# Two layer norms computed inside the graph convolutions' stage, with their row scales applied straight to layer 0's sums

## The chip, the cores and the metric

The kernel runs on one core of a Trainium2 chip. The metric is the device time of one launch in microseconds (us); three runs of the kernel before gave 3291.71, 3295.49 and 3296.66 us, with a median of 3295.49 us. The engines are named as the profile names them: PE is the matrix engine (TensorE), DVE is VectorE, ACT is ScalarE, POOL is GpSimd and SP is SyncE. A suffix Q (PEq, SPq) means the sequencer of that engine, which issues instructions and DMAs.

## The reference, cut to what matters

The network has four graph layers over 3125 nodes of 256 features and 50000 edges, each followed by a residual and a layer norm. The change touches the two norms on either side of layer 1:

```python
x = _layernorm(x + L0(x, ...))          # L0: relational message passing
x = _layernorm(x + L1(x, edge_index, w1, b1, w2, b2))

def _layernorm(x, eps=1e-05):           # over the 256 features of a node
    m = mean(x); v = var(x)
    return (x - m) / sqrt(v + eps)

def L1(x):                              # two graph convolutions, self loops added
    h = relu(conv(x, w1, b1))           # 256 -> 300
    return conv(h, w2, b2)              # 300 -> 256

def conv(x, w, b):
    deg  = segment_sum(ones, dst)
    dinv = rsqrt(deg)
    return segment_sum((x @ w)[src] * dinv[src] * dinv[dst], dst) + b
```

So a convolution is: scale every row by its own dinv, multiply with the matrix of edge counts (3125 x 3125), scale the resulting rows by dinv.

## The kernel before

Nodes lie in 26 windows of 128 (the 128 partitions); NL = 25 of them hold real nodes. `st.x` holds the features, 128 x 26*256 f32. `st.acc` holds, per window, 512 f32 words: layer 0 sums its result and x into the first 256, and its column 256 holds the number of incoming edges. The program is a chain of stages. Each stage is a block with its own semaphores, and between two stages all engines meet at a barrier, after which the semaphores of the stage are cleared.

The stages in question are, in this order:

1. `layer0_edges`, whose last work leaves the sums in `acc` and the bf16 edge counts in DRAM (`adjacency_table`, 25 slabs of 128 x 3200).
2. `layer_norm("ln0_")`, all on DVE but one square root. It takes the statistics of 26 windows out of `acc` (`bn_stats`, L695), seven small operations for mean and variance (L699 to L705), a square root on ACT (L736), a reciprocal (L707), and then one `tensor_scalar` per window, (acc - mean) * rstd, into `st.x` (L717). Both loops run as two rounds of 13 windows.
3. `layer1_convolutions`. DVE first makes degree and dinv (L1195 to L1198). Then the rows are scaled by dinv and cut into three bf16 parts (`take_first_apart`): DVE computes `whole = x * dinv` (L1209), ACT rounds it to the high part (L1315), DVE subtracts (L1214), ACT rounds the middle part (L1318), DVE subtracts once more (L1219). The parts of the first convolution lie in `acc` (`first_parts`, over layer 0's sums), those of the second in the SBUF tensor `counts` (`second_parts`), which otherwise is used only by the fp32 variant. PE runs 50 output windows, "conv n": n = 0 to 24 for the first convolution, 25 to 49 for the second. Each multiplies 25 blocks of edge counts, loaded by SP three slabs ahead, with the parts: per block one matmul of 512 columns (L1386) and one of 256 (L1387), at the last block L1389 and L1390. Convs 0 and 1 go together, block by block, right behind the parts as these are made. From conv 2 on, PE puts the transposition, w1 and w2 of window n-2 between the thirds of a conv. ACT (L1309) and DVE (`add_y`, L1224) take a finished first convolution out of PSUM; conv n waits for the y of window n-2. Ahead of the first `add_y`, DVE adds the bias b2 to the whole of `st.x` in one instruction (`shift_x`, L1204). DVE takes the w2 result apart (`take_second_apart`, L1231 to L1239). In convs 25 to 49 DVE adds the two halves of the sum to x with two operations (L1255, L1258) and writes the result to `acc`; conv n waits for the result of conv n-2, since they share a PSUM bank.
4. `layer_norm("ln1_")`, the same code as stage 2, from `acc` to `st.x`.
5. `layer2_tables`, which reads `st.x`.

The order of work within an engine is the order in which it is written; only the semaphores tie the engines together. Each stage has a second variant in fp32 (`fp32_rows`, `fp32_counts`, `fp32_program`) for graphs with high counts, chosen by a flag on the device (`heavy_flag`). It does not run with these inputs.

Of the kernel before, what the change touches and what calls it, by code (L numbers as in the profile page):

```python
# [24 lines left out]
ACT = mybir.ActivationFunctionType  # L25
# [1083 lines left out]
def layer1_convolutions(nc, st, ins):  # L1109
# [3 lines left out]

    KC = D // P
    KEPT, PIECES = 3, 5
    PIECE = NL // PIECES
# [3 lines left out]
    with ExitStack() as ctx:  # L1122
        phase_end(nc, ctx)

        def sb(name, shape, dt=F32):
            return ctx.enter_context(nc.sbuf_tensor("l1_" + name, shape, dt))
# [4 lines left out]
        def sem(name):  # L1131
# [2 lines left out]
        w1, w2, b1, b2 = sb("w1", [P, KC, HID1]), sb("w2", [HR, HC, D]), sb("b1", [HR, HC]), sb("b2", [P, D])  # L1134
        counts = sb("counts", [P, KEPT, NL, P])
        std = sb("std", [P, NW])
        y, y_t, z_t = sb("y", [P, 2, D]), sb("y_t", [P, 2, KC, P]), sb("z_t", [HR, 2, HC, P])
        few_counts = sb("few_counts", [P, SLOTS, NL, P], BF16)
        whole, rest = sb("whole", [P, SCRATCH, D]), sb("rest", [P, SCRATCH, D])
# [6 lines left out]
             "back_set", "out_set", "shifted"))  # L1146
        whole_set, high_set, rest_set, mid_set, parts_set, half_y_set, back_read, cut, half_out_set = (sem(n) for n in (
            "whole_set", "high_set", "rest_set", "mid_set", "parts_set", "half_y_set", "back_read", "cut", "half_out_set"))
        block = ctx.enter_context(nc.Block())
        acc = st.acc[:].rearrange("p (w f) -> p w f", w=NW)  # L1150
        first_parts = st.acc[:].bitcast(BF16).rearrange("p (w f) -> p w f", w=NW)
        second_parts = counts[:].rearrange("p s b d -> p (s b d)").bitcast(BF16).rearrange("p (b f) -> p b f", b=NL)

        @block.sync
        def _(sp):
# [35 lines left out]

        @block.vector
        def _(dve):
            def row_factors():
# [4 lines left out]
                dve.wait_ge(chain, 3)  # L1199

            def shift_x():
                dve.wait_ge(loaded, 64)
                x = st.x[:].rearrange("p (w f) -> p w f", w=NW)
                dve.tensor_tensor(x, x, b2[:].unsqueeze(1).broadcast_to([P, NW, D]), ALU.add).then_inc(shifted, 1)  # L1204
# [36 lines left out]
            def bf16_parts():  # L1241
                take_first_apart()
                shift_x()
                add_y(0)
                add_y(1)
                for w in range(NL):
                    take_second_apart(w)
                    if w + 2 < NL:
                        add_y(w + 2)
                dve.wait_ge(shifted, 1)  # L1250
                dve.tensor_copy(acc[:, NL:NW, 0:D], st.x[:].rearrange("p (w f) -> p w f", w=NW)[:, NL:NW, :])
                for w in range(NL):
                    dve.wait_ge(conv_sum, NL + w + 1)
                    here, bank = st.acc[:, WIDE * w:WIDE * w + D], summed[(NL + w) % 2]
                    dve.scalar_tensor_tensor(out=here, in0=bank[:, 0:D], scalar=st.dinv[:, w:w + 1],  # L1255
                                             in1=st.x[:, D * w:D * (w + 1)], op0=ALU.mult, op1=ALU.add).then_inc(half_out_set, 1)
                    dve.wait_ge(half_out_set, w + 1)
                    dve.scalar_tensor_tensor(out=here, in0=bank[:, D:2 * D], scalar=st.dinv[:, w:w + 1], in1=here,  # L1258
                                             op0=ALU.mult, op1=ALU.add).then_inc(out_set, 1)

            def fp32_rows():
                for w in range(NL):
# [8 lines left out]
                dve.wait_ge(shifted, 1)  # L1271
                dve.tensor_copy(acc[:, NL:NW, 0:D], st.x[:].rearrange("p (w f) -> p w f", w=NW)[:, NL:NW, :])
                for w in range(NL):
                    dve.wait_ge(conv_sum, NL + w + 1)
                    dve.scalar_tensor_tensor(out=st.acc[:, WIDE * w:WIDE * w + D], in0=summed[(NL + w) % 2][:, 0:D],
                                             scalar=st.dinv[:, w:w + 1], in1=st.x[:, D * w:D * (w + 1)],
                                             op0=ALU.mult, op1=ALU.add).then_inc(out_set, 1)

            heavy = heavy_flag(nc, dve, st)
            row_factors()  # L1280
            with dve.If(heavy < 1):
                bf16_parts()
            with dve.If(heavy > 0):
                fp32_rows()
            dve.wait_ge(out_set, NL)

        @block.scalar
        def _(act):
# [49 lines left out]
            act.activation(std[:], st.degree[:], ACT.Sqrt).then_inc(rooted, 1)  # L1338
            act.wait_ge(chain, 3)
            with act.If(heavy < 1):  # L1340
                bf16_parts()
            with act.If(heavy > 0):
                fp32_rows()

        @block.tensor
        def _(pe):
# [1755 lines left out]
def build(nc, ins, out):  # L3102
    with ExitStack() as ctx:
        st = State()

        def sb(name, shape, dt=F32):
            return ctx.enter_context(nc.sbuf_tensor(name, shape, dt))
# [44 lines left out]
        with ExitStack() as most:  # L3152
# [71 lines left out]
```

## Time and profile before

| what | value |
|---|---|
| runs | 3291.71, 3295.49, 3296.66 us; median 3295.49 |
| profiled execution | 3291.28 us, of which the span from first to last instruction is 3289.8 us |
| granted PE clock, mean | 0.837 |
| busy share of PE, DVE, ACT, POOL | 77%, 54%, 29%, 38% |
| first layer norm | DVE from 955.13 us on, next stage's first DVE operation at 975.74 us |
| convolutions' stage | 975.74 to 1472.69 us |
| second layer norm | 1474.26 to 1493.80 us, next stage's first instruction at 1494.72 us |

The page of the profile gives the chain of work that ended last only for the end of the program, where a third layer norm stands, so what bounds this stretch has to be read from the timeline. In a timeline row the numbers are start and length in us, then engine, line, operation, output and inputs; the bracket at the end tells how long the engine had been idle and what ended the wait. A row with x13 is thirteen instructions in a row; the length is then from the first one's start to the last one's end. Successive instructions of one engine overlap a little: the profiled duration of one is longer than the distance between two starts.

### The profile page before, as it was taken

What the parts mean: (1) busy time and instruction counts of PE and PEld (TensorE: products, weight loads), DVE (VectorE), ACT (ScalarE), POOL (GpSimd) and SP (SyncE); (2) the same over time, 40 slices, a digit from 0 to 9 for tenths busy, and PEclk for the clock granted to TensorE, in tenths of its full rate; (3) what the DMA queues carried; (4) which work ended last, traced back from release to release, by engine and by line L of the source; (5) the groups of instructions that cost most, each with busy time, mean ns of one, the idle gap of its engine ahead of it and who ended that gap; (6) DMA issues with size and microseconds to landing.
All of it is one profiled execution on the core that took longest, in us unless ns stands there. A gap on an engine that the chain in (4) does not pass through costs nothing. (4 is left out here: it accounts for less than half of the span.)

```text
span 3289.8 us, 53353 instructions
## 1 busy us (share of the span) xinstructions
PE 2532.3 (77%) x11674; PEld 1234.3 (38%) x11675; DVE 1762.3 (54%) x4730; ACT 939.9 (29%) x2011; POOL 1257.8 (38%) x1243
## 2 busy tenths in 40 slices
PE   5999866766649999987699999989959936544440
PEld 2444322222215666653233333358842203222220
DVE  3444477777774121112288888844437766544447
ACT  1222155555532110002255555532310002111101
POOL 0000077777720000001167777721118006777750
PEclk9999977777769999998899999999979965555555
DMA  4333544444432222322588888820027523333321
GB/s 140 163 163 163 208 129 143 142 128 140 139 108 74 71 81 81 100 71 105 174 261 263 263 263 263 263 83 1 1 64 215 130 71 112 93 98 99 98 82 39
DMA packets 190141, 434.65 MB, mean 132 GB/s; under 512 B 50557, under 2 KB 90500, under 8 KB 186517
## 3 DMA queue, kind: packets, MB, share of 16 engines
q0 software_dynamic: 69056, 205.60, 21.3%
q1 hardware_dynamic: 109684, 163.93, 15.9%
q10 hardware_dynamic: 11104, 61.94, 4.6%
q8 instruction: 92, 1.51, 0.2%
q14 instruction: 205, 1.67, 0.2%
HBM read 332.09 MB, written 99.25 MB: 131 GB/s over the span
## 5 line engine op out<-in xcount | busy, mean ns | idle before, releaser
L1660 POOL DMA_INDIRECT l2e_from_src<-message_src_table,src x392 | 379.5, 968 | 275.9 <-POOLq L1656 104.7
L823 POOL DMA_INDIRECT l_ring<-relation_table,src_type x392 | 393.0, 1003 | 130.0 <-issue 77.5
L1834 PE MATMUL l2e_edge_sum<-l2e_w_mix,l2e_mix 128*128 128x512 f32 x776 | 361.1, 608 | 27.3 <-DVE l2e_mix L1699 25.7
L408 PE MATMUL rel_pair<-rel_weights,rel_x_t 128*128 128x512 f32 x832 | 360.3, 596 | 21.8 <-DMA rel_x_t<-in_x_t 21.8
L2617 POOL DMA_INDIRECT l3a_near_ring<-attention_table,src x196 | 212.9, 1086 | 304.9 <-PE l3a_bank L2777 181.2
L1669 ACT ACTIVATE l2e_hidden<-l2e_hidden 128x512 f32<-128x512 f32 x392 | 242.2, 630 | 251.7 <-DVE l2e_hidden L1740 234.1
L1740 DVE TENSOR_TENSOR l2e_hidden<-l2e_edge_sum,l2e_from_src 128x512 f32<-128x512 f32 x392 | 256.4, 687 | 10.2 <-PE l2e_edge_sum L1834 4.4
L408 PEld LDWEIGHTS rel_pair<-rel_weights,rel_x_t 128*128 128x128 f32 x832 | 159.1, 191 | 222.3 <-issue 222.3
L1386 PE MATMUL l_summed<-acc,l_few_counts 128*128 128x512 bf16 x600 | 203.5, 385 | 40.0 <-DVE acc L1219 31.3
L1834 PEld LDWEIGHTS l2e_edge_sum<-l2e_w_mix,l2e_mix 128*128 128x128 f32 x776 | 140.5, 191 | 249.1 <-issue 158.8
L1531 POOL MEMSET acc<- 128x13312 f32 x1 | 11.2, 11192 | 558.8 <-POOLq L650 558.8
L2617 POOL DMA_INDIRECT acc<-attention_table,src x168 | 188.3, 1121 | 51.2 <-issue 51.2
L860 ACT ACTIVATE l_rows<-l_ring,weight 128x256 f32<-128x256 f32 x392 | 175.7, 499 | 85.4 <-DMA l_ring<-relation_table,src_type 84.9
L993 DVE TENSOR_SCALAR l_dst_hot<-iota_h,l_keys 128x400 bf16<-128x400 f16 x588 | 197.2, 335 | 0.0
L1386 PE MATMUL l_summed<-l_counts,l_few_counts 128*128 128x512 bf16 x600 | 196.6, 379 | 0.0
L2777 PE MATMUL l3a_bank<-l3a_slots,l3a_fold 128*128 128x264 f32 x196 | 121.2, 722 | 90.4 <-ACT l3a_slots L2664 51.0
L1387 PE MATMUL l_summed<-acc,l_few_counts 128*128 128x256 bf16 x600 | 165.5, 276 | 0.0
L1387 PE MATMUL l_summed<-l_counts,l_few_counts 128*128 128x256 bf16 x600 | 163.5, 273 | 0.0
L991 DVE TENSOR_SCALAR l_src_hot<-iota_h,l_keys 128x128 bf16<-128x128 f16 x588 | 148.5, 253 | 0.0
L819 POOL MEMSET l_rows<- 128x8 f32 x1 | 0.1, 114 | 368.3 <-POOLq L3075 368.3
L437 ACT ACTIVATE acc<-rel_pair 128x512 f32<-128x512 f32 x104 | 62.1, 597 | 254.8 <-PE rel_pair L408 254.6
L902 PE MATMUL l_counted<-l_dst_hot,l_src_hot 128*128 128x400 bf16 x196 | 72.7, 417 | 80.4 <-DVE l_dst_hot L993 55.5
(423 smaller groups left out, 4257.7 us busy)
## 6 DMA issues: line engine op xcount, KB each, us to landing
relation_table<-acc ACTq DMA_DIRECT2D x26, 2048.0 KB, 6.5
l_few_counts<-adjacency_table SPq DMA_DIRECT2D x50, 416.0 KB, 3.3
adjacency_table<-l_counts SPq DMA_DIRECT2D x25, 800.0 KB
l_few_counts<-adjacency_table SPq DMA_DIRECT2D x50, 384.0 KB, 3.9
l3a_row_bytes<-edge_byte_table SPq DMA_DIRECT2D x98, 192.0 KB, 3.5
l2e_dst_all<-dst_by_group_table SPq DMA_DIRECT2D x98, 128.0 KB
l2e_mix<-in_edge_attr_t SPq DMA_DIRECT2D x98, 128.0 KB
l2e_w_mix<-message_dst_table SPq DMA_DIRECT2D x98, 128.0 KB
```

Of the source, the lines that this page charges most:

```text
L408: last = pe.matmul(banks[b][:], x_t[:, h, k, :], st.rel_weights[:, b, :, k, :], start=(k == 0), stop=(k == KC - 1))
L823: pool.indirect_dma_start(ring[:, t % RING, :], None, st.rel_rows, bass.IndirectOffsetOnAxis(ap=st.src_type[:, t:t + 1], axis=0)).then_inc ...
L860: act.activation(rows[:, k, 0:D], ring[:, k, :], ACT.Copy, scale=st.weight[:, bass.ds(g * GROUP + k % GROUP, 1)]).then_inc(scaled, 1)
L991: dve.tensor_scalar(src_hot[:, slot, v, :], st.iota_h[:, 0:P], keys[:, u // TURN, u % TURN, h, 0, v:v + 1], None, ALU.is_equal)
L993: last = dve.tensor_scalar(dst_hot[:, slot, v, :], st.iota_h[:], keys[:, u // TURN, u % TURN, h, 1, v:v + 1], None, ALU.is_equal)
L1386: pe.matmul(bank[:, 0:2 * D], edges, parts[:, 0:2 * D], start=(b == 0), stop=False)
L1387: pe.matmul(bank[:, 0:D], edges, parts[:, 2 * D:PARTS], start=False, stop=False)
L1660: pool.indirect_dma_start(from_src[:, k, :], None, st.src_rows, bass.IndirectOffsetOnAxis(ap=st.src[:, t:t + 1], axis=0)).then_inc(src_in[ ...
L1669: act.activation(hidden[:, k, :], hidden[:, k, :], ACT.Relu).then_inc(relued, 1)
L1740: dve.tensor_tensor(hidden[:, k, :], edge_sum[k % GROUP][:], from_src[:, k, :], ALU.add).then_inc(all_added, 1)
L1834: pe.matmul(edge_sum[k][:], mix[:, h, k * P:(k + 1) * P], w_mix[:, h, :], start=True, stop=True).then_inc(attr_summed, 1)
L2617: pool.indirect_dma_start(rings[g % LAPS][:, t % GROUP, :], None, st.gat_rows, bass.IndirectOffsetOnAxis(ap=st.src[:, t:t + 1], axis=0)).t ...
```

## The change

The two calls of `layer_norm` around layer 1 are gone, and their work is done inside `layer1_convolutions`.

- Statistics, mean, variance and 1/std of layer 0's sums are made in `row_factors`, for 25 windows. `whole` is now (acc - mean) * (rstd * dinv), straight from `acc`, with two per-partition scalars.
- The first convolution's parts lie in `counts`, the second's in `acc`.
- The normalized x is written window by window (`place`), and b2 is added window by window (`shift`), in the loop over `take_second_apart`.
- The second convolution's result is written over `st.x`. Its layer norm runs in six batches of windows (5, 5, 5, 5, 3 and 2) as their results come out (`norm`); ACT takes the six square roots at the end of its program.
- Window 25, which holds no node, is neither normed nor copied.

```diff
+        first_parts = counts[:].rearrange("p s b d -> p (s b d)").bitcast(BF16).rearrange("p (b f) -> p b f", b=NL)
+        second_parts = st.acc[:].bitcast(BF16).rearrange("p (w f) -> p w f", w=NW)
+        BATCHES = ((0, 5), (5, 10), (10, 15), (15, 20), (20, 23), (23, NL))
...
             def row_factors():
                 dve.tensor_copy(st.in_edges[:], acc[:, :, D]).then_inc(chain, 1)
                 dve.tensor_single_scalar(st.degree[:], acc[:, :, D], 1.0, ALU.add).then_inc(chain, 1)
+                for w in range(NL):
+                    last = dve.bn_stats(stats[:, w, :], acc[:, w, 0:D])
+                link(last)
+                variances(0, NL)
                 dve.wait_ge(rooted, 1)
                 dve.reciprocal(st.dinv[:], std[:]).then_inc(chain, 1)
+                dve.wait_ge(var_rooted, 1)
+                link(dve.reciprocal(rstd[:], root[:]))
                 dve.wait_ge(chain, 3)
+                link(dve.tensor_tensor(row_scale[:], rstd[:], st.dinv[:, 0:NL], ALU.mult))
...
+            def place(w):
+                dve.tensor_scalar(st.x[:, D * w:D * (w + 1)], acc[:, w, 0:D], mean[:, w:w + 1], rstd[:, w:w + 1],
+                                  ALU.subtract, ALU.mult).then_inc(placed, 1)
+
+            def shift(w):
+                here = st.x[:, D * w:D * (w + 1)]
+                dve.wait_ge(placed, w + 1)
+                dve.tensor_tensor(here, here, b2[:], ALU.add).then_inc(shifted, 1)
...
+            def norm(n):
+                low, high = BATCHES[n]
+                dve.wait_ge(out_set, high)
+                for w in range(low, high):
+                    last = dve.bn_stats(stats[:, w, :], st.x[:, D * w:D * (w + 1)])
+                link(last)
+                variances(low, high)
+                dve.wait_ge(var_rooted, n + 2)
+                link(dve.reciprocal(rstd[:, low:high], root[:, low:high]))
+                for w in range(low, high):
+                    here = st.x[:, D * w:D * (w + 1)]
+                    dve.tensor_scalar(here, here, mean[:, w:w + 1], rstd[:, w:w + 1], ALU.subtract, ALU.mult).then_inc(normed, 1)
...
-                        dve.tensor_scalar(whole[:, i % SCRATCH, :], st.x[:, D * i:D * (i + 1)], st.dinv[:, i:i + 1], None,
-                                          ALU.mult).then_inc(whole_set, 1)
+                        dve.tensor_scalar(whole[:, i % SCRATCH, :], acc[:, i, 0:D], mean[:, i:i + 1], row_scale[:, i:i + 1],
+                                          ALU.subtract, ALU.mult).then_inc(whole_set, 1)
...
                 take_first_apart()
-                shift_x()
+                dve.wait_ge(loaded, 64)
                 add_y(0)
                 add_y(1)
                 for w in range(NL):
+                    place(w)
+                    shift(w)
                     take_second_apart(w)
                     if w + 2 < NL:
                         add_y(w + 2)
-                dve.wait_ge(shifted, 1)
-                dve.tensor_copy(acc[:, NL:NW, 0:D], st.x[:].rearrange("p (w f) -> p w f", w=NW)[:, NL:NW, :])
+                dve.wait_ge(shifted, NL)
...
+            for n, (low, high) in enumerate(BATCHES):
+                act.wait_ge(var_set, n + 2)
+                act.activation(root[:, low:high], var[:, low:high], ACT.Sqrt).then_inc(var_rooted, 1)
...
 def layer1(nc, st, ins):
     layer1_convolutions(nc, st, ins)
-    layer_norm(nc, st, "ln1_", st.acc, WIDE)
...
             layer0_edges(nc, st)
-            layer_norm(nc, st, "ln0_", st.acc, WIDE)
             layer1(nc, st, ins)
```

`variances` is the seven small operations of `layer_norm` on the chosen windows, and `link` makes DVE wait for the result of the instruction just issued. The line numbers below are those of each kernel itself, so one line of the kernel before stands at another number in the changed one: `whole` is L1209 before and L1274 after, `add_y` L1224 and L1289.

DVE at the start of the convolutions' stage, before, from the last round of the first layer norm's loop on. The names beginning with `l_` are tensors of this stage.

```order
2661 L711 REGISTER_ALU
2662 L711 COMPARE_AND_BRANCH
2663 L650 UNCONDITIONAL_BRANCH
2664 L1192 UNCONDITIONAL_BRANCH
2665 L2235 TENSOR_LOAD heavy_i
2666 L1195 COPY in_edges<-acc 128x26
2667 L1196 TENSOR_SCALAR degree<-acc 128x26
2668 L1198 RECIPROCAL dinv<-l_std 128x26
2669 L1281 REGISTER_ALU
2670 L1281 COMPARE_AND_BRANCH
2671 L1209 TENSOR_SCALAR l_whole<-x,dinv 128x256 x2
```

DVE at the same place of the changed kernel, from the stage's first instruction on:

```order
2583 L2309 TENSOR_LOAD heavy_i
2584 L1220 COPY in_edges<-acc 128x26
2585 L1221 TENSOR_SCALAR degree<-acc 128x26
2586 L1223 BN_STATS l_stats<-acc 128x6 x25
...
2593 L1217 TENSOR_SCALAR l_var<-l_var 128x25
2594 L1227 RECIPROCAL dinv<-l_std 128x26
2595 L1229 RECIPROCAL l_rstd<-l_root 128x25
2596 L1231 TENSOR_TENSOR l_row_scale<-l_rstd,dinv 128x25
2597 L1350 REGISTER_ALU
2598 L1350 COMPARE_AND_BRANCH
2599 L1274 TENSOR_SCALAR l_whole<-acc,l_mean,l_row_scale 128x256 x2
```

The statistics now stand in this stage, the 26 instructions that wrote x (L717) no longer stand ahead of `l_whole`, and one stage boundary between them is gone.

DVE where the first two convs are finished, before. `l_y` is what is taken out of PSUM (`l_summed`), `l_b` is b2, `l_back` the w2 result.

```order
2742 L1214 TENSOR_TENSOR l_rest<-l_whole,acc 128x256
2743 L1219 TENSOR_TENSOR acc<-l_rest,acc 128x256 x2
2744 L1204 TENSOR_TENSOR x<-x,l_b 128x6656
2745 L1224 SCALAR_TENSOR_TENSOR l_y<-l_summed,dinv,l_y 128x256 x2
2746 L1231 TENSOR_SCALAR l_whole<-l_back,dinv 128x256
2747 L1233 CAST l_counts<-l_whole 128x256
```

And DVE at that place in the changed kernel:

```order
2670 L1279 TENSOR_TENSOR l_rest<-l_whole,l_counts 128x256
2671 L1284 TENSOR_TENSOR l_counts<-l_rest,l_counts 128x256 x2
2672 L1289 SCALAR_TENSOR_TENSOR l_y<-l_summed,dinv,l_y 128x256 x2
2673 L1240 TENSOR_SCALAR x<-acc,l_mean,l_rstd 128x256
2674 L1246 TENSOR_TENSOR x<-x,l_b 128x256
2675 L1296 TENSOR_SCALAR l_whole<-l_back,dinv 128x256
2676 L1298 CAST acc<-l_whole 128x256
```

The wide addition of b2 that stood ahead of the two `l_y` is gone; one window's x is written and shifted behind them.

DVE at the end of the stage in the changed kernel; before, the last L1258 was followed at once by the branch out of the stage and then by the second layer norm of 26 windows, in the order of the first.

```order
2970 L1324 SCALAR_TENSOR_TENSOR x<-l_summed,dinv,x 128x256
2971 L1257 BN_STATS l_stats<-x 128x6 x2
2972 L1209 TENSOR_TENSOR l_total<-l_stats 128x2
...
2978 L1217 TENSOR_SCALAR l_var<-l_var 128x2
2979 L1261 RECIPROCAL l_rstd<-l_root 128x2
2980 L1264 TENSOR_SCALAR x<-x,l_mean,l_rstd 128x256 x2
2981 L1350 UNCONDITIONAL_BRANCH
```

Behind the last result only the batch of the last two windows is left.

## Rows read from the trace of the kernel before

**Rows 1.** Windows: stretch, PE, PEld, DVE, ACT, POOL busy us (instructions), PE clock, DMA share, GB/s.

```profile
1265.00:1450.00 185.00, 184.15 (x1138) 112.36 (x1137) 25.34 (x55) 2.04 (x7) 0.00 (x0) 1.00 0.29 97
```

**Rows 2.** Waits of DVE, 950 to 1500 us: total us, times, longest.

```profile
DVE l_whole L1231 <- PE l_back L1372: 206.9, 25, 12.3
DVE acc L1255 <- PE l_summed L1390: 171.3, 25, 7.1
```

**Rows 3.** Timeline, first layer norm to the first matmul of the convolutions.

```profile
955.13 8.59 DVE L695 BATCH_NORM_STATS2 ln_stats<-acc  x26 [5.16 <-PEq L760]
963.76 0.20 DVE L699 TENSOR_TENSOR ln_total<-ln_stats 128x26 f32<-128x26 f32 x1
...
965.22 0.32 DVE L707 RECIPROCAL ln_rstd<-ln_std 128x26 f32<-128x26 f32 x1 [0.29 <-ACT ln_std L736]
...
975.74 0.19 DVE L1195 COPY in_edges<-acc 128x26 f32<-128x26 f32 x1 [1.32 <-PEq L650]
...
976.86 0.62 DVE L1209 TENSOR_SCALAR l_whole<-x,dinv 128x256 f32<-128x256 f32 x2 [0.23 <-DVE dinv L1198]
...
979.20 0.58 PE L1386 MATMUL l_summed<-acc,l_few_counts 128*128 128x512 bf16 x1 [31.26 <-DVE acc L1219]
```

**Rows 4.** Timeline, end of convs 0 and 1, and conv 2's start.

```profile
1000.75 7.08 DVE L1204 TENSOR_TENSOR x<-x,l_b 128x6656 f32<-128x6656 f32 x1
...
1001.41 0.38 PE L1390 MATMUL l_summed<-acc,l_few_counts 128*128 128x512 bf16 x1
...
1001.57 0.84 ACT L1309 ACTIVATE l_y<-l_summed,dinv 128x256 f32<-128x256 f32 x2 [1.19 <-PE l_summed L1390]
1007.76 0.87 DVE L1224 SCALAR_TENSOR_TENSOR l_y<-l_summed,dinv,l_y 128x256 f32<-128x256 f32 x2
1008.29 0.61 PE L1386 MATMUL l_summed<-acc,l_few_counts 128*128 128x512 bf16 x1 [6.50 <-DVE l_y L1224]
...
1011.41 0.38 PE L1386 MATMUL l_summed<-acc,l_few_counts 128*128 128x512 bf16 x1
```

**Rows 5.** Timeline, last result of the convolutions to the next stage.

```profile
1472.21 0.48 DVE L1258 SCALAR_TENSOR_TENSOR acc<-l_summed,dinv,acc 128x256 f32<-128x256 f32 x1
1474.26 8.59 DVE L695 BATCH_NORM_STATS2 ln_stats<-acc  x26 [1.56 <-PEq L1122]
...
1489.51 4.29 DVE L717 TENSOR_SCALAR x<-acc,ln_mean,ln_rstd  x13 [0.15 <-issue]
...
1494.72 11.19 POOL L1531 MEMSET acc<- 128x13312 f32 x1 [558.80 <-POOLq L650]
```

**Rows 6.** Windows as in rows 1: within convs 0 and 1, and in the gap.

```profile
985.00:995.00 10.00, 10.00 (x56) 5.73 (x55) 10.00 (x33) 8.17 (x22) 0.00 (x0) 0.88 0.23 77
...
1003.00:1004.00 1.00, 0.00 (x0) 0.00 (x0) 1.00 (x1) 0.00 (x0) 0.00 (x0) 1.00 0.74 282
...
1010.00:1011.00 1.00, 1.00 (x5) 0.58 (x4) 0.00 (x0) 0.00 (x0) 0.00 (x0) 0.50 0.00 0
```

**Rows 7.** Groups by line, DVE: count, busy us, mean ns.

```profile
L1214 DVE TENSOR_TENSOR l_rest<-l_whole,acc 128x256 f32<-128x256 f32 x25 | 10.5, 419 | 0.2 <-ACT acc L1315 0.2
...
L1209 DVE TENSOR_SCALAR l_whole<-x,dinv 128x256 f32<-128x256 f32 x25 | 8.6, 348 | 0.2 <-DVE dinv L1198 0.2
...
L717 DVE TENSOR_SCALAR x<-acc,ln_mean,ln_rstd x78 | 25.6, 408 | 1.3 <-DVE ln_rstd L707 1.2 <-issue 0.2
```

**Rows 8.** Timeline, DVE: last w2 result, and two neighbouring results of the second convolution.

```profile
1274.04 0.48 DVE L1231 TENSOR_SCALAR l_whole<-l_back,dinv 128x256 f32<-128x256 f32 x1 [2.50 <-PE l_back L1372]
...
1447.32 0.48 DVE L1255 SCALAR_TENSOR_TENSOR acc<-l_summed,dinv,x 128x256 f32<-128x256 f32 x1 [7.12 <-PE l_summed L1390]
...
1455.44 0.48 DVE L1255 SCALAR_TENSOR_TENSOR acc<-l_summed,dinv,x 128x256 f32<-128x256 f32 x1 [7.12 <-PE l_summed L1390]
```

**Rows 9.** Groups by line, PE, 1008 to 1473 us.

```profile
L1386 PE MATMUL l_summed<-l_counts,l_few_counts 128*128 128x512 bf16 x600 | 196.6, 379 | 0.0
L1386 PE MATMUL l_summed<-acc,l_few_counts 128*128 128x512 bf16 x552 | 184.6, 381 | 6.5 <-DVE l_y L1224 6.5
```

More of the change, by code:

```diff
@@ L1136, in layer1_convolutions @@
         std = sb("std", [P, NW])
+        stats, total, square, diff = sb("stats", [P, NL, 6]), sb("total", [P, NL]), sb("square", [P, NL]), sb("diff", [P, NL])
+        mean, var, root, rstd = sb("mean", [P, NL]), sb("var", [P, NL]), sb("root", [P, NL]), sb("rstd", [P, NL])
+        row_scale = sb("row_scale", [P, NL])
         y, y_t, z_t = sb("y", [P, 2, D]), sb("y_t", [P, 2, KC, P]), sb("z_t", [HR, 2, HC, P])
@@ L1148, in layer1_convolutions @@
             "whole_set", "high_set", "rest_set", "mid_set", "parts_set", "half_y_set", "back_read", "cut", "half_out_set"))
+        linked, var_set, var_rooted, placed, normed = (sem(n) for n in ("linked", "var_set", "var_rooted", "placed", "normed"))
         block = ctx.enter_context(nc.Block())
         acc = st.acc[:].rearrange("p (w f) -> p w f", w=NW)
-        first_parts = st.acc[:].bitcast(BF16).rearrange("p (w f) -> p w f", w=NW)
-        second_parts = counts[:].rearrange("p s b d -> p (s b d)").bitcast(BF16).rearrange("p (b f) -> p b f", b=NL)
+        first_parts = counts[:].rearrange("p s b d -> p (s b d)").bitcast(BF16).rearrange("p (b f) -> p b f", b=NL)
+        second_parts = st.acc[:].bitcast(BF16).rearrange("p (w f) -> p w f", w=NW)
+        BATCHES = ((0, 5), (5, 10), (10, 15), (15, 20), (20, 23), (23, NL))
         @block.sync
@@ L1193, in _, with link, variances @@
         def _(dve):
+            done = [0]
+            def link(ins_):
+                done[0] += 1
+                ins_.then_inc(linked, 1)
+                dve.wait_ge(linked, done[0])
+            def variances(low, high):
+                of, here = stats[:, low:high, :], slice(low, high)
+                dve.tensor_tensor(total[:, here], of[:, :, 1], of[:, :, 4], ALU.add)
+                dve.tensor_tensor(square[:, here], of[:, :, 2], of[:, :, 5], ALU.add)
+                link(dve.tensor_tensor(diff[:, here], of[:, :, 1], of[:, :, 4], ALU.subtract))
+                dve.tensor_single_scalar(mean[:, here], total[:, here], 0.5, ALU.mult)
+                link(dve.scalar_tensor_tensor(out=diff[:, here], in0=diff[:, here], scalar=0.25, in1=diff[:, here],
+                                              op0=ALU.mult, op1=ALU.mult))
+                link(dve.scalar_tensor_tensor(out=var[:, here], in0=square[:, here], scalar=1.0 / D, in1=diff[:, here],
+                                              op0=ALU.mult, op1=ALU.add))
+                dve.tensor_single_scalar(var[:, here], var[:, here], EPS, ALU.add).then_inc(var_set, 1)
             def row_factors():
@@ L1246, in bf16_parts @@
                 for w in range(NL):
+                    place(w)
+                    shift(w)
                     take_second_apart(w)
@@ L1249, in bf16_parts @@
                         add_y(w + 2)
-                dve.wait_ge(shifted, 1)
-                dve.tensor_copy(acc[:, NL:NW, 0:D], st.x[:].rearrange("p (w f) -> p w f", w=NW)[:, NL:NW, :])
+                dve.wait_ge(shifted, NL)
                 for w in range(NL):
                     dve.wait_ge(conv_sum, NL + w + 1)
-                    here, bank = st.acc[:, WIDE * w:WIDE * w + D], summed[(NL + w) % 2]
-                    dve.scalar_tensor_tensor(out=here, in0=bank[:, 0:D], scalar=st.dinv[:, w:w + 1],
-                                             in1=st.x[:, D * w:D * (w + 1)], op0=ALU.mult, op1=ALU.add).then_inc(half_out_set, 1)
+                    here, bank = st.x[:, D * w:D * (w + 1)], summed[(NL + w) % 2]
+                    dve.scalar_tensor_tensor(out=here, in0=bank[:, 0:D], scalar=st.dinv[:, w:w + 1], in1=here,
+                                             op0=ALU.mult, op1=ALU.add).then_inc(half_out_set, 1)
                     dve.wait_ge(half_out_set, w + 1)
@@ L1259, in bf16_parts @@
                                              op0=ALU.mult, op1=ALU.add).then_inc(out_set, 1)
+                    norm_behind(w)
             def fp32_rows():
+                place_x()
                 for w in range(NL):
@@ L1270, in fp32_rows @@
                                       ALU.mult).then_inc(back_set, 1)
-                dve.wait_ge(shifted, 1)
-                dve.tensor_copy(acc[:, NL:NW, 0:D], st.x[:].rearrange("p (w f) -> p w f", w=NW)[:, NL:NW, :])
+                dve.wait_ge(shifted, NL)
                 for w in range(NL):
                     dve.wait_ge(conv_sum, NL + w + 1)
-                    dve.scalar_tensor_tensor(out=st.acc[:, WIDE * w:WIDE * w + D], in0=summed[(NL + w) % 2][:, 0:D],
-                                             scalar=st.dinv[:, w:w + 1], in1=st.x[:, D * w:D * (w + 1)],
-                                             op0=ALU.mult, op1=ALU.add).then_inc(out_set, 1)
+                    here = st.x[:, D * w:D * (w + 1)]
+                    dve.scalar_tensor_tensor(out=here, in0=summed[(NL + w) % 2][:, 0:D], scalar=st.dinv[:, w:w + 1],
+                                             in1=here, op0=ALU.mult, op1=ALU.add).then_inc(out_set, 1)
+                    norm_behind(w)
             heavy = heavy_flag(nc, dve, st)
             row_factors()
+            before = done[0]
             with dve.If(heavy < 1):
                 bf16_parts()
+            done[0] = before
             with dve.If(heavy > 0):
                 fp32_rows()
-            dve.wait_ge(out_set, NL)
+            dve.wait_ge(normed, NL)
         @block.scalar
@@ L1338, in _ @@
             act.activation(std[:], st.degree[:], ACT.Sqrt).then_inc(rooted, 1)
+            act.wait_ge(var_set, 1)
+            act.activation(root[:], var[:], ACT.Sqrt).then_inc(var_rooted, 1)
             act.wait_ge(chain, 3)
@@ L1343, in _ @@
                 fp32_rows()
+            for n, (low, high) in enumerate(BATCHES):
+                act.wait_ge(var_set, n + 2)
+                act.activation(root[:, low:high], var[:, low:high], ACT.Sqrt).then_inc(var_rooted, 1)
         @block.tensor
```

9 lines of the change are left out of this document (7 added, 2 removed).

## The prediction, made before the changed kernel was run

> **What bounds the kernel now.** The chain that ended last speaks only of the end of the program, so I read the stretch from 950 to 1500 us in four views: the windows, to see which engine is full; the waits of DVE, to see where it has room; the timeline at the three places where PE stands still; and the groups by line for the price of each operation. In the convolutions PE is full, 184.15 of 185 us at the full granted clock, while DVE is busy 25.34 us [rows 1]. DVE waits for PE in each of the last 25 convs, up to 7.1 us, and in each of the first 25 w2 results, 206.9 / 25 = 8.3 us on average [rows 2]. Ahead of the first matmul PE had been idle 31.26 us [rows 3]. A layer norm here is pure path, DVE alone at work; what of it goes beside PE's work goes from the time.
>
> The timeline shows three gaps of PE. First, from the start of the first layer norm (955.13) to the first matmul (979.20), all of it DVE work and one handover between stages [rows 3]. Second, 6.50 us between the end of convs 0 and 1 and the start of conv 2, ended by DVE's `add_y`; DVE came late to it because the 7.08 us addition of b2 stood in front [rows 4]. Third, from the last result (1472.21 + 0.48 = 1472.69) to the next stage (1494.72), 22.03 us [rows 5].
>
> **Part 1, the start.** Before, first statistics to first `whole` took 976.86 - 955.13 = 21.73 us [rows 3]. Now, counted from 955.13: the load of the flag stands in place of the loop's set-up. Its price shows only in the handovers: 1.32 us into the stage with the load [rows 3], 0.92 (1489.51 + 4.29 = 1493.80 to 1494.72) into one without [rows 5]; I take 0.2 us for the difference to the loop's set-up, bounds 0 and 0.5. Two small copies add 0.2. There are 25 statistics instead of 26, 8.59 / 26 = 0.33 less. The small chain up to the reciprocal's end stays as it was, to 965.22 + 0.32 = 965.54 [rows 3], so 1/std is ready at 965.54 + 0.2 + 0.2 - 0.33 = 965.6. The reciprocal for dinv, of the same form as L707 and 0.32 us long, lies in the wait for ACT's root, 0.29 us of which are idle before L707 [rows 3]; nothing, or 0.03. `row_scale` adds 0.24: a 26-wide operation lasts 0.20, and its result is seen 0.04 later (L695 ends at 963.72, L699 starts at 963.76) [rows 3]. From there to `whole` 0.23 as before [rows 3]. First `whole` at 966.1: **10.8 us saved**, bounds 10.3 and 11.1. The 2.34 us from there to the first matmul stay. The count slabs are loaded from the stage's beginning, now 10 us ahead of need, so no DMA wait takes the gap's place.
>
> **Part 2, convs 0 and 1.** Here DVE is full (10.00 of 10 us [rows 6]) and sets the pace with three operations per window, L1209, L1214 and L1219: 33 in 10 us, 0.91 us a window. `whole` gets a second per-partition scalar and so the price that L717 has now: 408 ns against 348 [rows 7]. The form is the same, f32 from SBUF to SBUF, 256 elements, subtract and multiply. 25 x 0.060 = **1.5 us lost**. The other bound is 0, if the difference hid somewhere, which an engine without idle time hardly can.
>
> The Trainium skill ("VectorE: DVE Perf Modes", section on the TRN2 errata) prices an SBUF to SBUF operation as 58 cycles plus elements over the mode's factor, with no term for a second scalar. By it both forms would cost the same and this term would be nothing; the rows differ by 60 ns, so the measurement decides.
>
> **Part 3, the second gap.** `add_y(0)` no longer stands behind the 7.08 us. It can start when the first of ACT's two operations is done: 1001.57 + 0.42 = 1001.99, plus 0.04. From the start of `add_y` to PE's matmul it was 1008.29 - 1007.76 = 0.53 [rows 4]. So PE would start at 1002.56 on the old scale instead of 1008.29: **5.7 us saved**, bounds 5.3 and 5.8. With it goes the clock. The granted clock was still 1.00 (2.4 GHz) from 1003 to 1004 and 0.50 (1.2 GHz) from 1010 to 1011 [rows 6]; only the matmul at 1011.41 is short again, 0.38 us against 0.61 [rows 4]. Until then PE did the five block pairs of conv 2 in 1011.41 - 1008.29 = 3.12 us. At the full clock a conv of 25 pairs takes 1455.44 - 1447.32 = 8.12 us [rows 8], 0.325 a pair, so five take 1.62. With 1.1 us of idle time instead of 6.5 the clock should stay: **1.5 us saved**, bounds 0 and 1.5.
>
> The work that stood there is moved and split into 25 `place` and 25 `shift`. A `place` is L717's form, a `shift` L1214's; with the wait between them 0.41 + 0.04 + 0.42 = 0.87 us per window. They are queued ahead of `take_second_apart`, for which DVE now waits 8.3 us on average [rows 2]; at the last window it is 2.50 [rows 8], still nearly three times the need. Cost nothing. If the cover were gone, each conv would take up to 0.87 us more, 22 us in all.
>
> The Trainium skill (same page and section) says that small tiles pay a fixed cost each and a large one pays it once, and advises 512 elements or more. By that rule splitting the addition of b2 into 25 speaks against the change. One piece took 7.08 us [rows 4], and 25 pieces at L1214's 419 ns are 10.5 us busy, so the rule holds for DVE's busy time; where DVE idles it changes the time by nothing.
>
> **Part 4, the batches of the second layer norm.** A batch of five: five statistics 5 x 0.33 + 0.08 = 1.7 us; the small chain with root and reciprocal at most what 26 columns took, 965.54 - 963.76 = 1.8 [rows 3]; five writes, 4.29 / 13 = 0.33 each, 1.7 [rows 5]; links 0.1 to 0.2: 5.4 us. DVE's wait per conv is 7.12 us [rows 8], so a batch fits within one conv, and PE has another whole conv of slack on top, since conv n waits only for the result of conv n-2. No cost.
>
> **Part 5, the end.** Behind 1472.69 [rows 5] there are now two statistics (0.74), the chain (1.8 as a bound from 26 columns), two writes (0.73) and the links (0.15): 3.4 us, DVE done at 1476.1. The handover out of the convolutions' stage was 1474.26 - 1472.69 = 1.57 us, with the setting up of a loop; the one into layer 2 was 0.92 [rows 5]. One of the two is left. The changed stage keeps its many semaphores, so I take 1.4, bounds 0.9 and 2.0. Layer 2 starts at 1477.5 instead of 1494.72: **17.2 us saved**, bounds 16.5 and 18.0. Layer 2 begins with its own loads behind the barrier, so everything behind moves along.
>
> **Sum.** 10.8 - 1.5 + 5.7 + 1.5 + 17.2 = 33.7 us. For the profiled execution (span 3289.8, whole 3291.28) that is a whole of 3257.6. It stood 4.2 us below the median of the three runs; I take the saving from the median: 3295.49 - 33.7 = **3261.8 us**. The terms' bounds together give 30.6 to 36.4 us; the three runs themselves spread over 5 us.
>
> **Rivals.**
> - *PE's clock in the opening stretch.* PE's work per window there, 2 x 0.325 = 0.65 us, now has to fill 0.97 us instead of 0.91. Should the clock not be granted, or be lost again, a window costs 2 x 3.12 / 5 = 1.25 us and PE sets the pace: up to 25 x 0.28 = 7.0 us more, and the 1.5 of part 3 gone: about 3270. For it: the share falls from 71% to 67%. Against: at 71% the clock held at 1.00 into the gap [rows 6], and with the slabs there early PE falls behind at first and has unbroken work. 0.06.
> - *The second scalar costs nothing* (the formula above as a mechanism): 3260.3. The rows speak against it. 0.04.
> - *The end is not as short.* The branch over the longer fp32 code and five more semaphores to clear could make the handover a long one. Priced at the largest that the rows show, the 5.16 us of DVE ahead of the first layer norm [rows 3], it is 3.8 us more than my 1.4: 3265.6. Against: the handovers next to this stage are 0.92 to 1.57 us. 0.06.
> - *The other side: the parts' swapped places slow PE.* All 1250 block pairs read their moving operand from the other tensor. It takes 33.7 / 1250 = 27 ns per pair of 325 to undo the gain, and anything above makes the kernel slower than before; 30 ns would give 3299. Against: the 512-column matmul took 381 ns from `acc` and 379 from `counts` [rows 9]. 0.02.
> - *The batches hold PE up.* This decides only from a batch longer than 7.1 + 8.1 us, three times my price. Were nothing of the first five hidden, they would cost 4 x 5.4 + 4.1 = 25.7 us: 3287.5. 0.02.
>
> **How the numbers follow.** My own case has 0.80. Its range is 3257 to 3267, from the bounds and the spread of runs. To take in most of the first and third rival I widen upwards: 3255 to 3269. About 0.2% (6.6 us) is what a measurement of this kernel can tell from no change. Only the swap, or an effect that I have not seen, leads to a gain below that: faster 0.96, same 0.02, slower 0.02.
>
> **What would show it.** In the profile of the changed kernel: no matmul between layer 0's end and about 968.4, and the first there; `whole` at 408 ns; DVE without idle time for 25 windows of 0.97 to 0.99 us; an idle time of PE of about 1.1 us ahead of conv 2 with the clock at 1.00 behind it; convs 27 to 49 at 8.12 us each and no wait of PE for DVE in them; about 3.4 us from the last result's end to DVE's last write, and 17 us less to layer 2's first instruction beyond the earlier shifts. The forecast is wrong if conv 2 starts at half clock, if a conv with a batch is longer than its neighbours, or if the stages behind 1480 us change in length.

## The result, and the profile after

The changed kernel ran in 3260.0 to 3267.46 us, median 3265.23, against a median of 3293.6 us of the kernel before: a ratio of 0.9909 with a 95% interval of 0.9895 to 0.9923, that is 30.0 us (25.4 to 34.6) faster; the two medians themselves lie 28.4 us apart. The forecast was 3261.8 us, within 3255 to 3269, and a saving of 33.7 us. One of thirteen executions of the kernel before (5401.76 us) and one of ten of split_b2_only below (3565.44 us) were far slower than the rest, and no ratio counts them.

The profiled execution had a span of 3258.5 us (3289.8 before). Of these 31.3 us the stretch that the change touches, from the barrier ahead of layer 1 (where ACT loads its table) to layer 2's first instruction, has 32.3: it was 1494.72 - 954.79 = 539.93 us and is 1464.75 - 957.09 = 507.66 us. What lies before and behind it came out 2.3 us longer and 1.3 us shorter, with unchanged code. I measure the experiments by this stretch: in thirteen profiled executions, whose code ahead of it and behind it is the same, it began between 954.8 and 964.6 us and what lies behind it took 1790.5 to 1795.8 us, while marks inside it repeat within about 0.2 us.

The start in the timeline of the changed kernel (start, length, engine, line, operation, idle time before it); it answers to [rows 3]:

```profile
957.09 1.28 ACT L1408 ACT_TABLE_LOAD   x1 [10.79 <-PEq L760]
957.15 0.19 DVE L1220 COPY in_edges<-acc 128x26 f32<-128x26 f32 x1 [5.20 <-PEq L760]
...
957.35 8.26 DVE L1223 BATCH_NORM_STATS2 l_stats<-acc 128x6 f32<-128x256 f32 x25
...
967.45 0.19 DVE L1231 TENSOR_TENSOR l_row_scale<-l_rstd,dinv 128x25 f32<-128x25 f32 x1
968.23 0.74 DVE L1274 TENSOR_SCALAR l_whole<-acc,l_mean,l_row_scale 128x256 f32<-128x256 f32 x2 [0.60 <-DVE l_row_scale L1231]
...
994.25 0.38 PE L1465 MATMUL l_summed<-l_counts,l_few_counts 128*128 128x512 bf16 x1
...
994.41 0.84 ACT L1379 ACTIVATE l_y<-l_summed,dinv 128x256 f32<-128x256 f32 x2 [1.20 <-PE l_summed L1465]
994.99 0.88 DVE L1289 SCALAR_TENSOR_TENSOR l_y<-l_summed,dinv,l_y 128x256 f32<-128x256 f32 x2 [1.32 <-ACT l_y L1379]
995.76 0.27 PE L1462 MATMUL l_summed<-l_counts,l_few_counts 128*128 128x256 bf16 x1 [1.13 <-DVE l_y L1289]
```

The first `whole` stands 11.14 us behind the barrier, 22.07 before. The wait of 6.50 us ahead of conv 2 [rows 4] has become 1.1. The record of conv 2's first matmul is missing here, so the bracket is a little long; jump_198 below, with the same code here, shows 0.91.

The windows of the changed kernel: stretch, busy us (instructions) of PE, PEld, DVE, ACT, POOL, PE's clock, DMA share, GB/s.

```profile
980.00:990.00 10.00, 8.22 (x41) 3.10 (x40) 10.00 (x31) 7.55 (x21) 0.00 (x0) 1.00 0.00 0
...
996.00:997.00 1.00, 1.00 (x8) 0.58 (x6) 0.62 (x2) 0.00 (x0) 0.00 (x0) 1.00 0.91 342
```

DVE is still full in convs 0 and 1. PE's clock is at 1.00 (2.4 GHz) from 974 us on, through these two convs and behind the gap, where [rows 6] had 0.50 with PE at work. In the convolutions nothing changed but what DVE does beside them. The waits of DVE in the changed kernel, as in [rows 2]:

```profile
DVE l_whole L1296 <- PE l_back L1447: 185.9, 25, 10.0
DVE x L1321 <- PE l_summed L1465: 147.8, 25, 7.1
```

They fell from 206.9 and 171.3 us: the moved work has gone into idle time of DVE. From `add_y(0)` to the last result it is 463.0 us against 464.5 before, the difference being the five slow block pairs.

The end, in the timeline of the changed kernel, answering to [rows 5]:

```profile
1458.00 0.48 DVE L1324 SCALAR_TENSOR_TENSOR x<-l_summed,dinv,x 128x256 f32<-128x256 f32 x1
1458.52 0.75 DVE L1257 BATCH_NORM_STATS2 l_stats<-x 128x6 f32<-128x256 f32 x2
...
1460.76 0.73 DVE L1264 TENSOR_SCALAR x<-x,l_mean,l_rstd 128x256 f32<-128x256 f32 x2
...
1464.75 11.19 POOL L1605 MEMSET acc<- 128x13312 f32 x1 [525.93 <-POOLq L1123]
```

DVE's last write ends at 1461.49 and layer 2 begins 3.26 us later. Nothing in the operations explains this; the next section narrows it down to a jump of DVE's sequencer.

### The profile page after: what moved, and what is told of

It reads as the page before. It is cut to its first block and busy times, and to the rows that moved or that the text cites. A ratio compares the mean times of both kernels' runs of the same rounds, so it can differ in the third digit from the quotient of the medians.

```text
span 3258.5 us, 53084 instructions
## 1 busy us (share of the span) xinstructions
PE 2530.0 (78%) x11615; PEld 1232.5 (38%) x11675; DVE 1773.4 (54%) x4790; ACT 939.8 (29%) x2016; POOL 1255.1 (39%) x1243
## 3 DMA queue, kind: packets, MB, share of 16 engines
q1 hardware_dynamic: 109684, 163.93, 15.8%
## 5 line engine op out<-in xcount | busy, mean ns | idle before, releaser
L1461 PE MATMUL l_summed<-acc,l_few_counts 128*128 128x512 bf16 x574 | 189.5, 379 | 0.0
L845 ACT ACTIVATE l_counts<-l_counted 128x400 bf16<-128x400 f32 x196 | 94.3, 502 | 160.1 <-PE l_counted L919 159.3
```

Source lines behind the costliest of these rows:

```text
L1461: pe.matmul(bank[:, 0:2 * D], edges, parts[:, 0:2 * D], start=(b == 0), stop=False)
```

## Experiments

"Tail" below is the time from the start of the last result's second operation to layer 2's first instruction, "handover" that from the end of DVE's last write. All numbers are of each kernel's own profile. Where no ratio stands, one execution was taken. The code for bf16 and that for fp32 stand one behind the other, so at the end of the first DVE's sequencer jumps over the second. The lengths of this jump are counted in DVE's operations in the fp32 code, without the waits for semaphores: 77 before, 223 in the changed kernel.

| kernel | first whole | add_y(0) | last result | layer 2 | tail | handover |
|---|---|---|---|---|---|---|
| before | 22.07 | 52.97 | 517.42 | 539.93 | 22.51 | 0.92 |
| changed | 11.14 | 37.90 | 500.91 | 507.66 | 6.75 | 3.26 |
| fold_first_only | 11.14 | 37.89 | 500.90 | 523.51 | 22.61 | 0.93 |
| fold_second_only | 22.07 | 52.96 | 517.63 | 522.33 | 4.70 | 1.21 |
| split_b2_only | 22.08 | 47.38 | 510.35 | 532.84 | 22.49 | 0.93 |
| short_jump | 11.14 | 37.89 | 500.90 | 505.60 | 4.70 | 1.21 |
| one_batch | 11.13 | 37.90 | 500.91 | 520.89 | 19.98 | 1.20 |
| one_scalar | 11.13 | 36.43 | 499.44 | 506.24 | 6.80 | 3.30 |
| early_jump | 11.14 | 37.91 | 500.91 | 505.01 | 4.10 | 1.30 |
| pool_half | 11.14 | 38.97 | 501.97 | 506.11 | 4.14 | 1.34 |
| jump_198 | 11.14 | 37.89 | 500.90 | 505.61 | 4.71 | 1.22 |
| jump_323 | 11.14 | 37.91 | 500.91 | 507.73 | 6.82 | 3.33 |
| before_long_jump | 22.07 | 52.97 | 517.40 | 542.15 | 24.75 | 0.92 |

(All columns in us; the first four from the barrier ahead of layer 1.)

**Half of the change alone: fold_first_only.** `BATCHES` empty, `layer_norm(nc, st, "ln1_", st.x, D)` behind the convolutions.

> The changed kernel with only its first half: layer 0's norm is folded in and b2 is added per window, but the second layer norm is a stage of its own again (in place on x). Theory A (three independent savings): the stretch from the barrier before layer 1 to layer 2's first instruction is 539.9 us before and 507.7 in the changed kernel; here it should be 539.9 - 16.5 = 523.4 us, that is 10.9 from the start, less 1.5 for the second scalar, plus 5.6 and 1.5 at the second gap; last result at 500.9 us from the barrier as in the changed kernel, then about 22 to 22.5 us to layer 2. Rival B (the folds help each other, for instance through stage boundaries): less than 12 or more than 20 us saved.

Measured 523.51, 16.4 saved; ratio 0.9953 (0.9936 to 0.9969). Theory A stands. The jump passes 125 operations here and nothing is lost at it.

**The other half: fold_second_only.** `layer_norm("ln0_")` and the wide `shift_x` back, `whole` again from x and dinv alone, the batches kept.

> Only the second half of the change: layer 0's norm is a stage of its own and writes x, b2 is added in one wide instruction ahead of the first add_y, and the second norm runs in batches inside the stage. Theory A: last result where it is before, 517.4 us after the barrier, then 6.7 us to layer 2: 524.2 us, 15.8 saved. If the jump over the fp32 code costs the missing 1.9 us (theory J), it should cost less here than in the changed kernel, since this fp32 code has no place operations and one addition of b2 (about 150 DVE rows against 200): a handover between 1.4 and 3.3 us. If it is the semaphores (theory S), the handover is 3.2 us here as well.

Measured 522.33 us, 17.6 saved; ratio 0.9943 (0.9926 to 0.996). The tail is 4.70, not 6.75: alone, this half gains 2 us more than within the whole change. The handover is 1.21, though nearly all the semaphores are there; that speaks against S. The halves add up to 34.0 us, the whole gives 32.3. The jump passes 174 operations here and 125 in the other half; only with both does it come to 223, and only there does the handover grow.

**One edit alone: split_b2_only.**

```diff
                 take_first_apart()
-                shift_x()
+                dve.wait_ge(loaded, 64)
                 add_y(0)
                 add_y(1)
                 for w in range(NL):
+                    shift(w)
                     take_second_apart(w)
...
-                dve.wait_ge(shifted, 1)
+                dve.wait_ge(shifted, NL)
```

Here `shift(w)` is the addition of b2 to one window of x.

> The kernel before with one edit: b2 is added window by window behind the first two add_y instead of in one wide instruction ahead of them. Theory A: PE's wait ahead of conv 2 falls from 6.5 to about 1.1 us and the clock stays at its full level: 5.6 + 1.5 = 7.1 us saved, stretch 532.8 us. Rival C (the clock does not depend on this gap): 5.6 us saved and five slow block pairs still at the start of conv 2.

532.84 us, 7.1 saved; ratio 0.9978 (0.9968 to 0.9988). The timeline of this kernel at conv 2:

```profile
1003.91 0.39 PE L1391 MATMUL l_summed<-acc,l_few_counts 128*128 128x512 bf16 x1 [0.92 <-DVE l_y L1228]
```

The first matmul lasts 0.39 us where [rows 4] have 0.61: the clock is kept, so rival C falls. `add_y(0)` comes 5.6 us earlier and the rest of the way to the last result is 1.5 us shorter. The edit splits the wide addition and moves it behind the urgent work; the wide one moved as it is was not tried.

**Who causes the long handover: short_jump.**

```diff
             with dve.If(heavy < 1):
                 bf16_parts()
-            done[0] = before
-            with dve.If(heavy > 0):
-                fp32_rows()
```

> The changed kernel with DVE's fp32 variant of this stage left out (it doesn't run with these inputs), so that DVE has no code to jump over at the stage's end; all semaphores stay. Theory J (the 3.25 us from DVE's last write to layer 2 hold about 2 us in which DVE waits for the instructions behind the jump): handover 1.2 to 1.5 us, stretch 505.8 us. Theory S (the clearing of more semaphores and the barrier itself): handover stays at 3.2 us. If the 0.60 us ahead of the first whole is of the same kind, it falls to 0.23.

505.60 us, handover 1.21; ratio 0.9904 (0.9888 to 0.9921). J stands and S falls. The 0.60 us ahead of `whole` stayed, so that is something else.

**What hiding gives: one_batch.** `BATCHES = ((0, NL),)`, so that all 25 windows are normed behind the last result.

> The changed kernel with one batch of 25 windows behind the last conv instead of six. It tells what hiding the batches gives and what the missing stage boundary gives. Hiding theory: 23 more statistics and 23 more writes behind the last result, 23 x (0.33 + 0.33) = 15.0 us, and 0.3 us for wider small operations: last result to layer 2 grows from 6.7 to 22.0 us, so the boundary alone was worth nearly nothing, since the handover out of this stage is long. Boundary theory: a stage less is worth 2 us or more, and the growth is 13 us or less.

The tail is 19.98 us, between the two numbers. Against the changed kernel it grew by 13.2, but this kernel's handover is again 1.20; its jump passes 183 operations, and it lies 3.8 us before the end of DVE's last write, so that a loss at it would be covered. Against short_jump, with the same handover, it grew by 15.3, which is what the hiding theory asks for. Against the kernel before (22.51) there are 2.5 us less from the boundary and the 26th window. So the tail's gain without the long handover, 22.51 - 4.70 = 17.8, is 15.3 from hiding and 2.5 from the boundary and the 26th window, which were not tried apart. Both theories had forgotten the handover's own 2 us.

**The second scalar: one_scalar.** `whole = acc * row_scale` with one scalar.

> The changed kernel with whole = acc * row_scale, the mean not subtracted there (that part of the computation is left out). Theory of rows 7: L1274 falls from 408 to 348 ns and convs 0 and 1 become 25 x 0.060 = 1.5 us shorter, the last result comes 1.5 us earlier. Rival (the price comes from reading acc with its wide rows, not from the second scalar): stays at 408 ns.

The last result comes 1.47 us earlier. In the groups by line `whole` lasts 416 ns in the changed kernel and 349 ns in this one, from the same `acc`:

```profile
L1274 DVE TENSOR_SCALAR l_whole<-acc,l_mean,l_row_scale 128x256 f32<-128x256 f32 x25 | 10.3, 416 | 0.6 <-DVE l_row_scale L1231 0.6
...
L1274 DVE TENSOR_SCALAR l_whole<-acc,l_row_scale 128x256 f32<-128x256 f32 x25 | 8.6, 349 | 0.6 <-DVE l_row_scale L1231 0.6
```

The price is the second scalar's, together with the subtraction that uses it, and not that of `acc`'s rows. The scalar and the subtraction were not tried apart.

**Is it the jump's length: jump_198, jump_323 and before_long_jump.** The first leaves `place_x()` out of DVE's `fp32_rows`, the second has it five times, the third puts 150 instructions into the `fp32_rows` of the kernel before.

> The changed kernel with 25 instructions fewer in DVE's fp32 variant (its place operations are left out there; it does not run with these inputs), so that the jump at the stage's end passes 198 instructions instead of 223. So far: no loss with 0, 77 and 174 passed (handover 1.2 us or less), 2.05 us lost with 223. Theory T (a limit: what is fetched ahead reaches so far and no farther): either 1.21 us, and the limit lies between 198 and 223, or 3.26 and it lies between 174 and 198; nothing between. Rival L (the loss grows with the length of the jump): about 2.3 us.

> The changed kernel with 100 more instructions in DVE's fp32 variant (its place operations five times; not run with these inputs), 323 passed instead of 223. Theory T: the loss stays at about 2.05 us, handover 3.26, last result to layer 2 6.75 us. Rival L: clearly more, 5 us or above.

> The kernel before with 150 more instructions in DVE's fp32 variant of the convolutions (not run with these inputs), so that its jump passes 227 instead of 77; nothing of the change is in it. Theory J (the length of the jump alone is the cause): the second layer norm's first operation comes 1.57 + 2.05 = 3.6 us after the last result's end, and the stretch to layer 2 is 542 us instead of 539.9. Rival (something else of the change, such as what the batches leave in the queue): 1.57 us as before.

Handover 1.22 with 198 operations passed, 3.26 with 223 and 3.33 with 323. In the kernel before, the same jump lengthened to 227 moved the second layer norm by 2.3 us, with nothing of the change in it:

```profile
1482.01 0.48 DVE L1258 SCALAR_TENSOR_TENSOR acc<-l_summed,dinv,acc 128x256 f32<-128x256 f32 x1
1486.33 2.06 DVE L695 BATCH_NORM_STATS2 ln_stats<-acc  x6 [3.84 <-PEq L1122]
```

3.84 us from the result's end (1482.49), where [rows 5] have 1.57. Rival L falls, and so does the rival of before_long_jump: the code that is passed is the cause. Theory T fits these runs. The records of DVE's sequencer show it too; this is the view by source line of the changed kernel, the branch over the fp32 code and the next one behind it:

```profile
L1353 DVEq COMPARE_BRANCH  x1: 63/63/63, 1460.8 to 1460.8; - x1
...
L1123 DVEq COMPARE_BRANCH  x1: 53/53/53, 1463.6 to 1463.6; - x1
```

2.8 us lie between the two, and the write between them ends at 1461.49. In jump_198 it is 0.7 us, up to the end of the last write; behind the first jump of early_jump (below), where nothing is waited for, it is 0.5.

The traces also hold the transfers of instructions (kind "instruction" in the view of the DMA queues), which tell more of what happens in the 2.8 us. Between the two branches of the changed kernel, 1460.77 to 1463.57, this view has one packet:

```profile
q14 instruction: 1, 0.01, 0.8%
```

It starts 1.0 us behind the jump and takes 0.34 us. One_scalar, jump_323 and before_long_jump, the other three with the loss, have such a packet at the same place. Jump_198 has none between its two branches, 1465.29 to 1466.05:

```profile
DMA packets 0, 0.00 MB, mean 0 GB/s; under 512 B 0, under 2 KB 0, under 8 KB 0
```

Nor has this queue one between these branches in the kernel before, the two halves, or early_jump at either of its jumps. So with the loss goes a load of instructions behind the jump; the records do not name its engine, and what fills the rest of the 2 us is not shown. In one_batch, whose jump passes only 183 operations, the queue has a packet too, 1.1 us behind the jump, while DVE still writes. That jump may have needed the load as well, when 194 and 198 did not. So length alone need not be what decides: every edit that changed the length also moved the place in the program where the jump ends, and the two were not tried apart.

**A version faster than both kernels: early_jump.** The long bodies end at window 21, while DVE has 7 us to wait; a short pair of bodies holds the rest, and the last batch is one window.

```diff
+        BATCHES = ((0, 5), (5, 10), (10, 15), (15, 20), (20, 24), (24, NL))
+        TAIL = 22
...
             with dve.If(heavy > 0):
                 fp32_rows()
+            before = done[0]
+            with dve.If(heavy < 1):
+                bf16_results(TAIL, NL)
+            done[0] = before
+            with dve.If(heavy > 0):
+                fp32_results(TAIL, NL)
```

> The changed kernel with DVE's choice between the bf16 and the fp32 code made twice: the long bodies end at window 21, a short pair of bodies holds windows 22 to 24, and the last batch of the norm is one window instead of two (batches 5, 5, 5, 5, 4, 1). Theory J: the long jump now falls into an idle time of 7.1 us and the one at the end is short: handover 1.3 us, and 0.66 us less for the last batch: last result to layer 2 from 6.7 to about 4.2 us, 2.5 us less in all. Theory S: only the 0.7 us of the batch.

505.01 us, 2.65 less than the changed kernel; ratio 0.9888 (0.9871 to 0.9905) to the kernel before, median 3258.14 us. The first jump passes 194 operations and cost nothing even unhidden (0.5 us to the next branch): it is the shortening that helps. The last 0.6 us, against short_jump's 505.60, come from the smaller last batch. That it is faster than the changed kernel is shown by the stretch; the ratios' intervals overlap.

**A step further: pool_half.** On top of early_jump, GpSimd makes the low part of 12 windows.

> early_jump, and on top of it GpSimd makes the low part (the second subtraction) of every other window of the first convolution, 12 of 25, while DVE sets the pace there. DVE saves 12 x 0.335 = 4.0 us of its 25 x 0.995. Theory D (DVE alone sets the pace): convs 0 and 1 end 4 us earlier, since GpSimd needs 0.73 us (its addition of this shape in layer 2) in every 1.8 us. Rival P (the two engines hinder each other at SBUF, or PE now waits for GpSimd's parts): DVE's operations get longer than 0.42 us and less than 2 us is saved.

1.1 us slower than early_jump in the stretch, ratio 0.9886 (0.987 to 0.9902). DVE's timeline in it:

```profile
985.83 0.75 DVE L1277 TENSOR_SCALAR l_whole<-acc,l_mean,l_row_scale 128x256 f32<-128x256 f32 x1
...
987.50 0.90 DVE L1284 TENSOR_TENSOR l_rest<-l_whole,l_counts 128x256 f32<-128x256 f32 x1
```

GpSimd's operations run from 985.44 and 987.44 on; beside them, one DVE operation each takes 0.75 or 0.90 us instead of 0.41; the whole stretch has 12 GpSimd operations and 11 such long ones of DVE. Over 25 windows `whole` averages 488 ns (417 in early_jump) and the first subtraction 510 (428). Rival P, in its first form: 12 operations of 0.335 us went, and more came back in the others (DVE ends its part of convs 0 and 1 0.85 us later). That SBUF is the place where the two engines meet was not tested.

## Why the prediction was right, point by point

- **Part 1, the start: right.** 10.93 us saved in place of 10.8. That it is so close is in part luck, as two errors cancel. The statistics start 0.26 us behind the barrier, where the sum had 0.74 (0.34 as before, 0.2 for the flag's load and 0.2 for the two copies); and there are 0.60 us of idle time ahead of `whole` instead of 0.23. What these 0.37 us are, the runs leave open.
- **Part 2, the second scalar: right.** 1.47 us for 1.5, tied to the scalar and its subtraction by one_scalar. The groups show 416 ns for 408. The Trainium skill's formula ("VectorE: DVE Perf Modes", section on the TRN2 errata), with no term for the second scalar, does not agree with 349 ns for one and 416 for two.
- **Part 3, the second gap and the clock: right.** 7.1 us for 5.7 + 1.5, shown by itself in split_b2_only. `place` and `shift` cost nothing, as said.
- **Part 4, the batches: right.** The last result stands at 500.91 us with and without them, fold_first_only against the changed kernel.
- **Part 5, the end: the handover was mis-sized.** 15.8 us saved instead of 17.2. DVE needed 3.0 us behind the last result, 0.4 less than the bound of 26 columns; the handover took 3.26 where I took 1.4 with a bound of 2.0. I had taken it from handovers whose jumps pass 77 instructions or none, and had not worked out that the change makes this one pass 223. The rival on the end had the right place; it put the excess over my 1.4 at 3.8 us where it was 1.9, and named the semaphores beside the jump.
- **The sum.** 33.7 forecast, 32.3 in the stretch, 30.0 (25.3 to 34.6) in the timed runs. The rest of the difference to 3265.23 lies within what the unchanged parts scatter (954.8 to 964.6 us ahead of the stretch). The prediction named a changed length of the stages behind as a sign against it; they came out 1.3 us shorter, within the 1790.5 to 1795.8 us that they take in the thirteen executions.
- **The rivals.** The clock in the opening stretch held at 1.00 with PE busy 8.22 of 10 us. The prediction's argument that it had held at a share of 71% before was not what [rows 6] show: PE, behind at half clock at first, was busy 10.00 of 10 us there. The second scalar was not free. The swapped places of the parts did nothing: 379 ns from `acc` and 379 from `counts`. The batches held nothing up.

## What to carry to other kernels

A stage in which one engine works alone is worth its full length when its work fits into the idle time of that same engine beside another's; the price of each piece comes from rows already there. When an engine is late, look at what stands ahead of the late instruction in its own queue: one wide operation that nobody waits for cost 7.1 us of PE's time and clock. And code that does not run can cost time: work out how much a jump passes, and keep it short where nothing covers it. Putting a long one where the engine waits anyway should do too, but no run here shows a costly jump hidden for certain.

## What the runs showed of the hardware

- A jump of DVE's sequencer over 77, 125, 174, 194 or 198 operations cost nothing to be seen; over 223, 227 or 323 it cost 2.0 to 2.3 us, nearly the same for all three, and a packet of instructions was loaded 1.0 us behind it. In one_batch (183) such a packet stands there too, and the jump came 3.8 us before DVE's last write ended, so a loss would have been covered. Whether length sets the limit, or where the jump ends, was not tried.
- A second per-partition scalar, with the operation that uses it, costs a `tensor_scalar` of 256 f32 elements 60 ns (408 for 348 [rows 7]) to 67 ns (416 for 349, one_scalar).
- Beside GpSimd's operations on the same tensors single DVE operations took up to twice as long (0.90 us for 0.41, pool_half).
- The granted clock was still at 1.00 behind an idle time of PE of 0.9 us (split_b2_only, jump_198), and at 0.50 behind one of 6.5 [rows 6].
